# Edge attributes loaded four groups at a time, and a weight split moved into activation buffers

### What does this kernel compute?

```python
nodes_i = node_states[vertices[:, 0]]
nodes_j = node_states[vertices[:, 1]]
messages = _mlp3(jnp.concatenate([nodes_i, nodes_j, edges], axis=1), mW1, mb1, mW2, mb2, mW3, mb3)
summed = segment_sum(messages, vertices[:, 0], N) + segment_sum(messages, vertices[:, 1], N)
upd_in = jnp.concatenate([node_states, summed, attention], axis=1)
return _mlp3(upd_in, uW1, ub1, uW2, ub2, uW3, ub3)
```

### What does the change do?

`e_raw` grows from two slots of one group to two slots of four groups. Each half of a slot is filled by one transfer of 512 KB (64 rows of 8 KB), so 32 transfers replace 128 of 128 KB. The first two chunks are requested at the start, where before the first two groups were; a later chunk is requested when the last group of the chunk two before it has been through the first layer. The high and low parts of the node weights' split no longer have buffers of their own: they lie in the slots of `h1_hi` and `h1_lo` that the odd groups use later.

```diff
--- before.py
+++ after.py
@@ -48,6 +48,7 @@
     PAD = 2 * VT
     HOT = 2
     PAIR_ATT = 32
+    CG = 4
     assert D == P and 2 * ED == P and H == 2 * P and GROUPS % 2 == 0
 
     table_a = nc.dram_tensor("table_a", [N, H], F32).ap()
@@ -111,8 +112,6 @@
         one_r = sb("one_r", [1, P], F32R)
 
         u_node = sb("u_node", [P, 2, H])
-        u_node_hi = sb("u_node_hi", [P, 2, H], F32R)
-        u_node_lo = sb("u_node_lo", [P, 2, H], F32R)
 
 
         stats = sb("stats", [P, NC, 6])
@@ -164,7 +163,7 @@
         cb3 = sb("cb3", [P, NC, D])
 
 
-        e_raw = sb("e_raw", [P, 2, GE])
+        e_raw = sb("e_raw", [P, 2, CG, GE])
         h1_hi = sb("h1_hi", [P, 2, KH, GE], F32R)
         h1_lo = sb("h1_lo", [P, 2, KH, GE], F32R)
         h2_sb = sb("h2_sb", [P, KH, GE])
@@ -176,6 +175,8 @@
 
         during = dist[0:NW, :, :].rearrange("p t n -> p (t n)").bitcast(F32)
         h_hi, h_lo = inc[:, 2, :], inc[:, 3, :]
+        u_node_hi = h1_hi[:, 1, 0, :].rearrange("p (k n) -> p k n", k=2)
+        u_node_lo = h1_lo[:, 1, 0, :].rearrange("p (k n) -> p k n", k=2)
         w1_hi, w1_lo = inc[:, 1, 0:2 * H], inc[:, 1, 2 * H:4 * H]
         iota_f = ct_sb[:, 0, :]
         xb_sb = x_sb
@@ -344,23 +345,24 @@
             for to, frm in loads:
                 sp.dma_start(to, frm).then_inc(ld_w, 16)
 
-            def load_edges(g, b):
-
-                cols = edge_attr_t[:, bass.ds(g * GE, GE)]
-                sp.dma_start(e_raw[0:ED, b, :], cols).then_inc(e_loaded[b], 16)
-                sp.dma_start(e_raw[ED:P, b, :], cols).then_inc(e_loaded[b], 16)
-
-            load_edges(0, 0)
-            load_edges(1, 1)
+            def load_edges(chunk):
+
+                b = chunk % 2
+                cols = edge_attr_t[:, chunk * CG * GE:(chunk + 1) * CG * GE]
+                for half in range(2):
+                    rows = slice(half * ED, (half + 1) * ED)
+                    sp.dma_start(e_raw[rows, b, :, :].rearrange("p g n -> p (g n)"), cols).then_inc(e_loaded[b], 16)
+
+            load_edges(0)
+            load_edges(1)
 
             sp.wait_ge(tab_ready, NC)
             sp.dma_start(table_a.rearrange("(c p) n -> p c n", p=P), tab_sb[:, :, 0, :]).then_inc(tab_stored, 16)
             sp.dma_start(table_b.rearrange("(c p) n -> p c n", p=P), tab_sb[:, :, 1, :]).then_inc(tab_stored, 16)
-            for i in range(GROUPS // 2 - 1):
-                for b in range(2):
-
-                    sp.wait_ge(z1t_psum, KH * (2 * i + b) + KH)
-                    load_edges(2 * i + b + 2, b)
+            for chunk in range(2, GROUPS // CG):
+
+                sp.wait_ge(z1t_psum, KH * CG * (chunk - 1))
+                load_edges(chunk)
             for pair in range(NC // 2):
                 sp.wait_ge(out_ready, pair + 1)
                 rows = slice(2 * pair * P, 2 * (pair + 1) * P)
@@ -529,11 +531,12 @@
 
                 part = slice(k * P, (k + 1) * P)
                 if k == 0:
-                    pe.wait_ge(e_loaded[b], 32 * (n + 1))
+                    chunk = g // CG
+                    pe.wait_ge(e_loaded[chunk % 2], 32 * (chunk // 2 + 1))
                     wait(pe, h1_lo_ready, 2 * g)
                     for h in range(KH):
                         rows = slice(h * ED, (h + 1) * ED)
-                        nc.tensor.matmul(z1t_bank[h][:, :], w1e_sb[rows, h * P:(h + 1) * P], e_raw[rows, b, :],
+                        nc.tensor.matmul(z1t_bank[h][:, :], w1e_sb[rows, h * P:(h + 1) * P], e_raw[rows, chunk % 2, g % CG, :],
                                          start=True, stop=False, skip_group_check=True)
                 for t in range(GT):
                     if k == 0 and t % 2 == 0:
```

### Where does the old version spend its time?

The page is one execution under the profiler, slowest core; times in us unless marked ns, Lnnn a source line. Parts: engine busy times, 40 slices in busy tenths (PEclk is TensorE's granted clock), DMA queues, the critical chain, the costliest instruction groups (busy, mean ns, idle before and its releaser), DMA issues.

```text
span 809.7 us, 13327 instructions
## 1 busy us (share of the span) xinstructions
PE 769.5 (95%) x4262; PEld 597.7 (74%) x4262; DVE 628.2 (78%) x1449; ACT 486.7 (60%) x649; POOL 551.9 (68%) x532
## 2 busy tenths in 40 slices
PE   4857999999999999999999999999999999997987
PEld 2535777787777778777777877777787777776757
DVE  5846888888888888888888888888888887867644
ACT  3315666666766666676666667666666766663631
POOL 3077777777777777777777777777777777774000
PEclk9959999999999999999999999999999999999999
DMA  5334334444433444444344444434444443341000
GB/s 156 105 111 124 113 116 123 124 122 124 125 116 115 124 124 124 124 119 125 111 122 124 124 125 124 119 117 122 123 121 123 124 123 113 117 118 53 2 0 27
DMA packets 42311, 90.02 MB, mean 111 GB/s; under 512 B 11009, under 2 KB 17666, under 8 KB 42242
## 3 DMA queue, kind: packets, MB, share of 16 engines
q0 software_dynamic: 24576, 67.14, 27.8%
q1 hardware_dynamic: 17666, 22.03, 9.3%
HBM read 86.51 MB, written 2.62 MB: 110 GB/s over the span
## 4 chain that ended last, share of the span: by engine, by line
POOL 66%; issue 20%; PE 9%; DMA 2%; DVE 2%; ACT 1%; DVEq 0%; SPq 0%; POOLq 0%
POOL tab_sb L418 33%; POOL tab_sb L422 32%; PE bank L703 2%; PE bank L575 1%; DMA table_b<-tab_sb 1%; PE bank L662 1%; PE bank L496 1%; PE bank L670 0%; DMA b_row<-mb 0%; PE bank L656 0%; ACT dist L756 0%; PE bank L499 0%; DMA tab_sb<-table_b,ends_i 0%; PE bank L498 0%; PE bank L497 0%
## 5 line engine op out<-in xcount | busy, mean ns | idle before, releaser
L418 POOL DMA_INDIRECT tab_sb<-table_a,ends_i x256 | 276.4, 1080 | 100.5 <-issue 77.7
L422 POOL DMA_INDIRECT tab_sb<-table_b,ends_i x256 | 265.3, 1036 | 78.0 <-issue 78.0
L756 ACT ACTIVATE dist<-iota_h,neg_mid 128x1024 f16<-128x1024 f16 x256 | 292.7, 1144 | 0.0
L915 DVE TENSOR_SCALAR inc<-dist,half_gap,times 128x1024 fp32r<-128x1024 f16 x256 | 210.2, 821 | 24.8 <-ACT dist L756 24.5
L750 ACT ACTIVATE h_sb<-bank,b_sb 128x512 f32<-128x512 f32 x128 | 87.5, 684 | 182.8 <-PE bank L554 182.8
L575 PE MATMUL bank<-inc,m_hi 128*128 128x512 f32 x512 | 170.4, 414 | 0.0
L575 PE MATMUL bank<-inc,m_lo 128*128 128x512 f32 x512 | 159.8, 393 | 0.0
L955 DVE TENSOR_TENSOR tab_sb<-tab_sb 128x512 f32<-128x512 f32 x128 | 87.7, 686 | 89.5 <-DMA tab_sb<-table_b,ends_i 89.5
L964 DVE TENSOR_SCALAR oh_key<-iota_h,key_f,minus_base 128x258 bf16<-128x258 f16 x330 | 131.8, 399 | 0.0
L564 PE MATMUL bank<-w_sb,h_sb 128*128 128x128 f32 x1024 | 126.0, 277 | 0.2
L744 ACT ACTIVATE h_hi<-bank 128x512 fp32r<-128x512 f32 x128 | 75.9, 593 | 82.0 <-PE bank L542 82.0
(11 more groups left out here) (170 smaller groups left out, 570.4 us busy)
## 6 DMA issues: line engine op xcount, KB each, us to landing
e_raw<-edge_attr_t SPq DMA_DIRECT2D x128, 128.0 KB, 3.2
tab_sb<-table_a,ends_i POOLq DMA_INDIRECT x256, 3.1
tab_sb<-table_b,ends_i POOLq DMA_INDIRECT x256, 3.0
table_a<-tab_sb SPq DMA_DIRECT2D x1, 1024.0 KB, 4.6
table_b<-tab_sb SPq DMA_DIRECT2D x1, 1024.0 KB, 8.9
x_sb<-x SPq DMA_DIRECT2D x1, 512.0 KB, 3.9
w_sb<-mW SPq DMA_DIRECT2D x2, 256.0 KB, 3.3
out<-oh_key SPq DMA_DIRECT2D x4, 128.0 KB, 1.9
```

Source lines behind the costliest of these rows:

```text
L418: nc.gpsimd.indirect_dma_start(got[:, b, t, 0, :], None, table_a, bass.IndirectOffsetOnAxis(ap=ends_i[:, 0, tile:tile + 1], axis=0),).then ...
L422: nc.gpsimd.indirect_dma_start(got[:, b, t, 1, :], None, table_b, bass.IndirectOffsetOnAxis(ap=ends_i[:, 1, tile:tile + 1], axis=0),).then ...
L756: nc.scalar.activation(dist[:, t, :], iota_h[:, :], ACT.Abs, bias=neg_mid[:, bass.ds(g * GT + t, 1)]).then_inc(dist_ready, 1)
L915: nc.vector.tensor_scalar(inc[:, t, :], dist[:, t, :], half_gap[:, tile], times[:, tile], ALU.is_equal, ALU.mult).then_inc(inc_ready, 1)
```

### How long did it take before?

| | |
|---|---|
| median of 3 runs | 815.49 us (811.13 to 815.83) |
| the profiled execution, time | 811.41 us |
| the profiled execution, span | 809.7 us |
| TensorE matmul busy | 769.5 us (95%) |
| VectorE busy | 628.2 us (78%) |
| GpSimd busy | 551.9 us (68%) |
| ScalarE busy | 486.7 us (60%) |
| moved by DMA | 90.02 MB, mean 111 GB/s |
| mean granted TensorE clock | 0.985 |

### What was predicted before the run?

The prediction took GpSimd's gathers to set the pace, with TensorE having hardly any slack. It summed 815.5 + 0 to 3 - 0 to 2 us to a forecast of 815 us, no change, range 809 to 822 us.

### Did it help?

The edit cost 2.8% of the run time.

| | before | after |
|---|---|---|
| median of 10 runs each | 814.82 us (809.53 to 819.86) | 838.22 us (831.23 to 843.92) |
| span of the profiled execution | 809.7 us | 836.2 us |
| first gather starts | 40.3 us | 43.7 us |
| GpSimd busy issuing the 512 gathers | 541.7 us | 564.8 us |
| gathers that took 1.8 us or longer | 3 | 19 |

The change makes the kernel slower: ratio 1.0278, 95% interval 1.0231 to 1.0326 (one run of the changed kernel, 843.92 us, was in the slower state and is left out of the ratio). The medians differ by 23.4 us and the two profiled executions by 26.5 us: the one of the kernel before took 811.41 us, 3.4 us less than its median.

The account below looks back on a forecast made before the run.

Parts of the forecast that it names:

- GpSimd's gathers set the pace: Where the change acts: 512 gathers of 1,080 and 1,036 ns mean, plus 697 us of issue idling; row adders wait for GpSimd.
- The edge transfers are on nobody's path, and 96 fewer issues on SyncE remove nothing: Edge loads land 3.2 us after issue, groups take about 10.9 us; removing 96 issues on SyncE's queue removes nothing from the end.
- The split's new home adds no wait: The node weights' split, moved into activation slots, was claimed to add no wait.
- A burst lets a gather behind it land 3 us late: 1 MB per four groups takes an estimated 3 us at 319 to 350 GB/s, so a gather behind may land that late.
- GpSimd is never stopped by a buffer, so the loss should not repeat; 0 to 3 us in all: TensorE may stall up to 3 us after a burst, but without repeating, as no buffer stopped GpSimd: 0 to 3 us in all.
- GpSimd's issue time did not respond to an edge load: With an edge load issued at 54.4 us, the gather at 55.45 us took 0.94 us like those before it.
- The first gather keeps its place: At the start 1.5 MB more is loaded, but queues idle from about 16 to 32 us, so the first gather does not move.
- The strongest other way, 829 us, by a TensorE that can't catch up: Bursts delay 14 gathers' groups by 3 us, 42 us at most, a third likely left; slower by over 1% got 0.15.

### Why was the prediction wrong?

The main cause of the measured outcome: loading 1 MB of edge attributes at once, every four groups, makes GpSimd's 512 gather instructions take 23.1 us longer (564.8 us against 541.7), and these set the end. With the same layout and the same larger load at the start, but 256 KB after every group, the kernel took 816.27 us and its gathers 544.5; with the 1 MB requested at once in the small transfers of the kernel before it took 831.74 us and its gathers 560.6; with no reload at all 816.00 us.

Point by point:

- *GpSimd's gathers set the pace.* Right. In the two profiled executions the start of the first gather (3.4 us later) and the gathers' own time (23.1 us more) add up to the 26.5 us between the two spans, and no gather waited for a buffer before or after.
- *The edge transfers are on nobody's path, and 96 fewer issues on SyncE remove nothing.* Right: without any reload the kernel was no faster (ratio 1.0021, interval 0.9990 to 1.0051).
- *The split's new home adds no wait.* Right: with the split there and 256 KB loaded after every group the ratio was 1.0009.
- *A burst lets a gather behind it land 3 us late.* Right in size: beside one load the gathers landed up to 6.3 us after issue, against a median of 2.8 over the run. The Trainium skill, page "DMA: Bandwidth & Descriptors", section "Queues, rings and completion order", says that a DMA engine takes turns between its queues a whole packet at a time; the late gathers agree with that, though no run here shows a single turn.
- *GpSimd is never stopped by a buffer, so the loss should not repeat; 0 to 3 us in all.* This is the step that failed. It took the gathers' duration as fixed and asked only whether a buffer would stop GpSimd. None did, yet four groups took 45.0 us in the mean in place of 43.5: about 1.5 x 14 = 21 us. After each of the 14 loads an addition waited 2.5 to 3.3 us for its late rows, which shifted VectorE against the gathers, and gathers that then met VectorE's instructions at a bad moment took longer: 19 of them took 1.8 us or more, where the kernel before had 3.
- *GpSimd's issue time did not respond to an edge load.* The evidence was one gather of 0.94 us at 55.45 us, beside a load at 54.4 us, and 0.94 or 0.95 us for the eleven before it. There VectorE had no incidence instruction yet (one that builds a tile of the incidence matrix, 0.8 us; the first begins at 66.29 us), and the load was of 256 KB. As far as it goes the reading is right: after the change too, 26 gathers beside a megabyte load and clear of VectorE's additions and incidence instructions took 0.94 or 0.95 us. But the page of the kernel before showed means of 1.08 and 1.04 us over the run against 0.94 at its start; that difference of some 58 us over 512 gathers was the sign that something in the steady stretch sets their duration, and it was not asked what.
- *The first gather keeps its place.* Not in the two profiled executions, 43.7 against 40.3 us. But it is not tied to the 2 MB alone: with the same 2 MB loaded at the start, and each later megabyte requested in small transfers, the first gather began at 40.7 us. Nor did it cost time that shows in the medians: without any reload the first gather began at 44.2 us, and the kernel took 816.00 us against 815.43.
- *The strongest other way, 829 us, by a TensorE that can't catch up.* That the time comes near is luck, as the mechanism is another: GpSimd's gathers still set the end. TensorE's waits for the additions rose from 18.1 to 34.4 us, and the additions wait for gathers that land late or are issued late.

The explanation has three layers. That the amount at once is the cause is shown by runs. That the place of VectorE's instructions against the gathers sets the gathers' duration is shown too: moving one pair of one-hot instructions of each group, with no DMA changed, took the kernel before from 816.85 to 854.42 us and its gathers from 541.7 to 582.8, and in that order the bursts cost nothing that shows. That the hold is a port which the two engines share was not isolated by a run, and neither was the link between a burst and VectorE's shift, which is read from the trace (2.5 to 3.3 us of wait at an addition after each load). A guess made on the way fell: that the meeting of a gather with one certain pair, an incidence instruction and the addition right behind it, was the whole of it. With one-hot instructions put between the two in the changed kernel, gathers of 1.8 us or more fell from 19 to 2, but those between 1.4 and 1.6 us rose from 23 to 92, and the kernel took 850.61 us. Which order would be best is open.

### What carries over to other kernels?

Where GpSimd issues gathers back to back and sets the pace, the duration of a gather instruction is not a constant. It depends on how VectorE's instructions lie against it, so compare the mean with the shortest ones in the trace and look at what VectorE did during the long ones. What shifts VectorE against GpSimd, a late landing or a reordered pair of instructions of 0.25 and 0.40 us, cost 16 to 38 us here; no order was found that gave time back. Larger transfers are no gain in themselves where the transfers are hidden behind other work: split a prefetch so that a gather beside it still lands before the instruction that needs its rows would have to wait longer than it does anyway (here 512 KB at once was free and 1 MB cost 2.8%).

### What did the runs show of the hardware that was not expected?

- A gather instruction of 128 rows takes 0.95 us undisturbed, 1.42 us when a 0.8 us VectorE instruction (fp16 in, fp32 out, 1,024 elements a partition) began 0.2 us ahead of it, 1.02 us when it began 0.6 to 0.8 us ahead of it, and 2.02 us when an fp32 addition with two SBUF inputs follows that one at once. A VectorE instruction that reads PSUM, in the same place, did not hold it (1.42 us, at 395.74 us of the kernel before).
- Moving two one-hot instructions of each group (0.25 and 0.40 us) ahead of the two row additions costs 4.7% of the time of the whole kernel.
- TensorE's early matmuls, 128x512, ran at two speeds at the same granted clock of 1.00. In the kernel before each took 0.40 us from 24 us on, with 0.23 us between starts; in the profiled execution after they took 0.63 us, with 0.43 us between starts, until at least 35 us. The table stores began 4.6 us later (34.7 against 30.1 us), of which 3.4 us reached the first gather. The first gather began at 39.6, 40.3 and 40.7 us in three of the eight profiled kernels and at 43.6 to 44.2 us in the other five, with 1 or 2 MB loaded at the start. Of those with the larger load one was early, so the load alone does not decide it; what does is open. It is at most 3.4 of the 26.5 us.
